# Up-projection in 32x32 tiles, and a new order of work in the domain stage

## What was changed

The hidden rows and the expert output of a block are laid out with four sequences in a row (index h for rows, q within a row) instead of the other way round, so that one copy (`keep`, 128x128) takes the place of `spread`'s four, and no block-diagonal tile and no zeroing load are needed. The up-projection becomes 16 products in 32x32 tiles of the array, four for each of the four feature groups. `residual` is split off `up` and stands one block ahead, with `gate` and `back` between. The loop starts one step earlier. The five `post` products and their copies move from the last windows into the domain loop, one a step. ScalarE normalises first in each step. `response` comes one step earlier, and in the drain `gate` and `strength` of the last block come ahead of the responses. The loads of `dW` come some windows earlier, the bias rows are made from fewer products, and VectorE's order follows.

```diff
--- before.py
+++ after.py
@@ -223,19 +221,15 @@
                 ld(sp, wi[:, w % NWI, :], l1_w[:, 0, bass.ds(e, 1), :].rearrange("p o n -> p (o n)"), f"ld_wi{w % NWI}")
                 after(sp, "mm2_done", w - NWI + 1)
                 ld(sp, wo[:, w % NWI, :], l1_w[:, 1, bass.ds(e, 1), :].rearrange("p o n -> p (o n)"), f"ld_wo{w % NWI}")
-                if w == 6:
-                    sp.wait_ge(s["zeros_done"], 1)
-                    ld(sp, eobd[:, :, :, :, :].rearrange("p g h q o -> p (g h q o)"), zeros[:, :], "eobd_zero")
-                if w == 12:
+                if w == 9:
 
                     sp.wait_ge(s["dG_done"], 16)
                     ld(sp, dw_dram, dG[:, :], "dwd_done")
-                if w == 16:
+                if w == 13:
                     sp.wait_ge(s["dwd_done"], 16)
-                if 16 <= w < 16 + Q:
-                    q = w - 16
-                    ld(sp, dW[A * q:A * q + A, :, :],
-                       dw_dram.rearrange("(h q) (a o) -> q a h o", q=Q, a=A)[q], "dW_done")
+                if w in (13, 17, 21, 25):
+                    h = (w - 13) // 4
+                    ld(sp, dW[A * h:A * h + A, :, :], dw_dram.rearrange("(h n) (a o) -> h a n o", h=H, a=A)[h], "dW_done")
 
...
@@ -412,8 +406,6 @@
             for w in range(W + 1):
                 if 0 <= w - 4 < W:
                     to_order(w - 4)
-                if POST + 1 < w <= POST + 6:
-                    copies(w - POST - 1)
                 if w < W:
 
                     after(act, "mm2_done", w - 1)
@@ -433,7 +425,6 @@
                     act.wait_ge(s["sorted_done"], 1)
                     act.activation(saf[:, 1, :], saf[:, 2, :], ACT.Tanh, scale=0.5).then_inc(s["saf_a"], 1)
             act.wait_ge(s["hb2_done"], 1)
-            act.wait_ge(s["eobd_zero"], 16)
 
             def gate_h1(k):
                 act.wait_ge(s["h1_mm"], k + 1)
@@ -448,13 +439,11 @@
                 act.activation(stg[:, :], bk[7][:, 64:65], ACT.Tanh, bias=hb2[:, :], scale=0.5)\
                    .then_inc(s["tanh_done"], 1)
 
-            def spread(i):
+            def keep(i):
 
                 act.wait_ge(s["eo_mm"], i + 1)
-                after(act, "up_done", i)
-                for q in range(Q):
-                    last = act.activation(eobd[A * q:A * q + A, :, :, q, :], blocks(q), ACT.Copy)
-                last.then_inc(s["eobd_done"], 1)
+                after(act, "up_done", i - 1)
+                act.activation(eo[:, i % 2, :], bk[1][:, 0:H * S], ACT.Copy).then_inc(s["eo_done"], 1)
 
             def hidden(i):
                 act.wait_ge(s["down_done"], i + 1)
@@ -479,25 +468,33 @@
                    .then_inc(s["x2T_done"], 1)
 
 
-            for t in range(-1, NQ + 4):
-                if t == 1:
-                    to_order(W - 1)
-                if 0 <= t < NQ:
-                    spread(t)
-                if 0 <= t - 4 < NQ:
+            for t in range(-2, NQ):
+                if t >= 1:
+                    normalize(t - 1)
+                if 0 <= t + 1 < NQ:
+                    keep(t + 1)
+                if t + 2 < NQ:
+                    hidden(t + 2)
+                if t <= 2:
+                    copies(t + 3)
+                if t < 1:
+                    to_order(W - 1 + t)
+                if t >= 4:
                     gate_tanh(t - 4)
-                if 0 <= t + 1 < NQ:
-                    hidden(t + 1)
-                if t < 1:
-                    to_order(W - 2 + t)
-                if t == -1:
-                    copies(5)
-                if 0 <= t - 2 < NQ:
-                    x2_T(t - 2)
-                if 0 <= t - 3 < NQ:
+                if t >= 3:
                     gate_h1(t - 3)
-                if 0 <= t - 1 < NQ:
-                    normalize(t - 1)
+                if t >= 1:
+                    x2_T(t - 1)
+            z = NQ - 1
+            gate_tanh(z - 3)
+            gate_h1(z - 2)
+            normalize(z)
+            gate_tanh(z - 2)
+            x2_T(z)
+            gate_h1(z - 1)
+            gate_tanh(z - 1)
+            gate_h1(z)
+            gate_tanh(z)
 
         @block.vector
         def _(dve):
...
@@ -585,7 +582,10 @@
                                   const(m, rows_).rearrange("p (k o) -> p k o", o=1).broadcast_to([rows_, NB, 7]), ALU.mult)\
                    .then_inc(s["of_slot_done"], 1)
             dve.tensor_scalar(order[:, :], const("slots")[:, 0:B], at[:, 0:1], at[:, 2:3], ALU.subtract,
-                              ALU.is_equal).then_inc(s["order_done"], 1)
+                              ALU.is_equal)
+            dve.tensor_scalar(order_t[:, :, :].rearrange("b h (i q) -> b i h q", q=Q),
+                              const("slots")[:, 0:B].rearrange("b (i h q) -> b i h q", h=H, q=Q), at[:, 0:1], at[:, 2:3],
+                              ALU.subtract, ALU.is_equal).then_inc(s["order_done"], 1)
             dve.wait_ge(s["ld_ids2"], 16)
             dve.tensor_copy(e2f[:, 0:1], e2c_i[:, :]).then_inc(s["e2f_a"], 1)
             dve.wait_ge(s["e2f_a"], 1)
...
@@ -763,25 +767,22 @@
                 dve.wait_ge(s["shift_done"], 1)
 
             for t in range(NQ):
-                if t >= 3:
-                    pool_sum(t - 3)
+                statistics(t)
+                variance(t)
+                if t >= 2:
+                    pool_sum(t - 2)
+                if t >= 1:
+                    scale(t - 1)
                 if t >= 4:
                     strengths(t - 4)
-                if t >= LAG:
-                    finish(t - LAG)
-                statistics(t)
-                variance(t)
-                if t >= 1:
-                    scale(t - 1)
+                    finish(t - 4)
             z = NQ - 1
-            pool_sum(z - 2)
             strengths(z - 3)
-            finish(z - 4)
             pool_sum(z - 1)
+            finish(z - 3)
+            strengths(z - 2)
             scale(z)
             shift(z)
-            strengths(z - 2)
-            finish(z - 3)
             pool_sum(z)
             finish(z - 2)
             strengths(z - 1)
...
@@ -936,10 +938,9 @@
 
                 pe.wait_ge(s["sorted_done"], 1)
                 pe.wait_ge(s["xT_done"], 3)
-                for q in range(Q):
-                    cols = slice(64 + A * q, 64 + A * q + A)
-                    mm(bk[7][0:B // Q, cols], oh2r[:, q:B:Q], dbt, start=True, stop=False)
-                    last = mm(bk[7][0:B // Q, cols], oh2r[:, q:B:Q], det, start=False, stop=True)
+                for h in range(H):
+                    cols = slice(64 + A * h, 64 + A * h + A)
+                    last = mm(bk[7][0:B // H, cols], oh2r[:, h, :], dsum[:, :], start=True, stop=True)
                 last.then_inc(s["bias_mm"], 1)
 
             x_turn(0)
...
@@ -964,42 +965,42 @@
                     pe.wait_ge(s["sorted_done"], 1)
                 if 0 <= w - 1 < W:
                     to_tokens(w - 1)
-                if w == 6:
+                if w == 7:
                     bias_rows()
-                if POST < w <= POST + 5:
-                    post(w - POST)
 
             def down(i):
                 pe.wait_ge(s["x1T_done"], min(W, (QB * (i + 1) + E1 * (Q - 1)) // Q))
                 after(pe, "hid_done", i)
                 if i == 0:
                     pe.wait_ge(s["gelu_done"], W * IC)
-                v = x1T[:, :, SO * QB * i:SO * QB * (i + 1)].rearrange("p g (h q o) -> p g h q o", q=Q, o=SO)
-                for q in range(Q):
-                    last = mm(bk[0][A * q:A * q + A, 0:H * S].rearrange("p (h g o) -> p g h o", h=H, g=G), dwt,
-                              v[:, :, :, q, :], start=True, stop=True)
+                for h in range(H):
+                    a0 = SO * (QB * i + Q * h)
+                    last = mm(bk[0][A * h:A * h + A, 0:H * S].rearrange("p (g k) -> p g k", g=G), dwt,
+                              x1T[:, :, a0:a0 + SO * Q], start=True, stop=True)
                 last.then_inc(s["down_done"], 1)
 
             def expert(i):
                 if i == 0:
 
-                    pe.wait_ge(s["dW_done"], 16 * Q)
+                    pe.wait_ge(s["dW_done"], 16 * H)
                     pe.wait_ge(s["brow3_done"], 16)
                     pe.wait_ge(s["in_group_done"], 1)
                 pe.wait_ge(s["hid_done"], i + 1)
-                after(pe, "eobd_done", i)
+                after(pe, "eo_done", i)
+                for h in range(H):
+                    rows = slice(A * h, A * h + A)
+                    mm(bk[1][rows, 0:H * S], brow3[:, i, rows], in_group[:, :, :, :].rearrange("k g q o -> k (g q o)"),
+                       start=True, stop=False)
                 for q in range(Q):
-                    rows = slice(A * q, A * q + A)
-                    mm(bk[1][rows, 0:H * S], brow3[:, i, rows], in_group[:, :, :].rearrange("k g s -> k (g s)"), start=True,
-                       stop=False)
-                for h in range(H):
-                    for q in range(Q):
```

(83 more changed lines are left out.)

## What the kernel has to compute

```python
hidden = gelu(x @ down_W.T + down_b)                     # 128 -> 32
hidden = where(valid, hidden @ expert_W[idx].T + expert_b[idx], hidden) + domain_emb[idx]
x = layernorm(hidden @ up_W.T + up_b + x) * ln_gamma + ln_beta
strength = sigmoid(relu(x.mean(1) @ gate_w1.T + gate_b1) @ gate_w2.T + gate_b2) * sigmoid(safety) * knob
out = x + strength[:, None] * ((x @ basis) @ basis.T[:, :R] @ resp_w.T + resp_b + safety_bias)
```

## The kernel as it stood

| | |
|---|---|
| time, median of 3 runs | 165.42 us (164.46 to 165.44) |
| the profiled execution: its own time / its span | 166.79 us / 164.9 us |
| busy: PE, DVE, ACT, POOL | 146.2, 112.5, 106.5, 98.0 us |
| 121 to 126 us: PE, ACT busy of 5.00 | 4.09, 4.88 us |
| 136 to 141 us: PE, ACT busy of 5.00 | 4.59, 4.00 us |
| 151 to 156 us: PE busy of 5.00, granted clock | 4.38 us, 0.55 |
| up-projections begin (timeline) | 115.74, 118.80, 122.49, ..., 130.00, 134.10, 138.50, 143.26 us |
| response of one block (timeline) | 0.38 + 1.05 us |

### Its profile

The page is one execution under the profiler, slowest core; times in us unless marked ns, Lnnn a source line. Parts: engine busy times, 40 slices in busy tenths (PEclk is TensorE's granted clock), DMA queues, the critical chain, the costliest instruction groups (busy, mean ns, idle before and its releaser), DMA issues. The chain is left out here.

```text
span 164.9 us, 4726 instructions
## 1 busy us (share of the span) xinstructions
PE 146.2 (89%) x1447; PEld 133.4 (81%) x1447; DVE 112.5 (68%) x532; ACT 106.5 (65%) x333; POOL 98.0 (59%) x199
## 2 busy tenths in 40 slices
PE   6899999989999959899999998999889889984970
PEld 2589999889998958799999997986667777874960
DVE  0776588878887876669878887433357878667730
ACT  3052685936879765587887866475689998856310
POOL 5152368886879785677887773213256655778342
PEclk9955799999999999999999999999999999998576
DMA  4568598996998999858787777200000001011222
GB/s 89 220 171 302 175 325 269 312 318 195 276 330 262 245 227 289 280 178 292 256 278 249 232 247 230 70 0 0 4 0 4 4 4 64 13 57 64 107 100 114
DMA packets 18299, 28.24 MB, mean 171 GB/s; under 512 B 6441, under 2 KB 6882, under 8 KB 18274
## 3 DMA queue, kind: packets, MB, share of 16 engines
q1 hardware_dynamic: 16220, 22.16, 43.1%
q0 software_dynamic: 1584, 5.24, 9.9%
q10 hardware_dynamic: 470, 0.53, 1.1%
HBM read 25.02 MB, written 2.65 MB: 168 GB/s over the span
## 5 line engine op out<-in xcount | busy, mean ns | idle before, releaser
L868 PE MATMUL bank<-xT,wi 128*128 128x128 f32 x304 | 41.8, 281 | 3.1 <-DMA wi<-in_l_w 3.1
L423 ACT ACTIVATE hT<-bank,vecW 128x128 f32<-128x128 f32 x152 | 43.0, 372 | 2.0 <-PE bank L868 2.0
L882 PE MATMUL bank<-wo,hT 128*128 128x128 f32 x304 | 42.2, 282 | 0.0
L868 PEld LDWEIGHTS bank<-xT,wi 128*128 128x128 f32 x304 | 37.6, 195 | 4.4 <-DMA wi<-in_l_w 4.1
L882 PEld LDWEIGHTS bank<-wo,hT 128*128 128x128 f32 x304 | 36.9, 192 | 0.4
L280 POOL TENSOR_TENSOR gsv<-Zp,phalf 64x1 f32<-64x1 f32 x32 | 22.8, 713 | 20.7 <-DVE Zp L637 20.5
L408 ACT ACTIVATE x1T<-bank,vecW 128x128 f32 x38 | 17.4, 458 | 26.2 <-PE bank L890 26.2
L292 POOL TENSOR_TENSOR rstd<-ve,mhalf 128x1 f32<-128x1 f32 x38 | 20.9, 551 | 3.2
L606 DVE SCALAR_TENSOR_TENSOR xr<-xg,tr,xr 128x128 f32<-128x128 f32 x40 | 16.6, 428 | 3.4 <-ACT xr L369 3.4
L633 DVE BATCH_NORM_STATS2 bst<-bank 128x6 f32<-128x128 f32 x38 | 10.9, 288 | 9.4 <-PE bank L882 9.3
L652 DVE TENSOR_SCALAR y<-bank,mv,rstd 128x128 f32<-128x128 f32 x38 | 15.2, 399 | 0.6 <-POOL rstd L292 0.6
(11 more groups left out here) (212 smaller groups left out, 279.1 us busy)
## 6 DMA issues: line engine op xcount, KB each, us to landing
wi<-in_l_w SPq DMA_DIRECT2D x38, 256.0 KB, 4.0
wo<-in_l_w SPq DMA_DIRECT2D x38, 256.0 KB, 3.6
prm<-in_params SPq DMA_DIRECT2D x1, 852.5 KB, 5.7
dw_by_batch<-dG SPq DMA_DIRECT2D x1, 512.0 KB, 4.7
dW<-dw_by_batch SPq DMA_DIRECT2D x4, 128.0 KB, 6.8
eobd<-zeros SPq DMA_DIRECT2D x1, 256.0 KB, 3.7
cst<-in_const_f ACTq DMA_DIRECT2D x1, 193.5 KB, 5.7
cst<-in_const_f ACTq DMA_DIRECT2D x1, 182.0 KB, 2.6
```

What stands on the lines that cost most here:

```text
L423: act.activation(hT[:, w % 2, c * NP:(c + 1) * NP], half(w, c), ACT.Gelu, bias=vecW[:, c, w:w + 1]).then_inc(s["gelu_done"], 1)
L868: last = mm(half(w, c), wi[:, w % NWI, c * D:(c + 1) * D], xT[:, w, :], start=True, stop=True)
L882: last = mm(OT[w % 3][:, 0:NP], hT[:, w % 2, c * NP:(c + 1) * NP], wo[:, w % NWI, c * D:(c + 1) * D], start=False, stop=(c == IC - 1))
```

## On the chip

The edit saved 5.7% of the run time.

The changed kernel takes 155.92 us (median of four, 154.70 to 156.07) against 165.43 us: the ratio is 0.9427, 95% interval 0.9357 to 0.9498, a gain of 9.5 us where 3.7 us were forecast, and below the low end of the range. The profiled execution took 155.93 us with a span of 154.1 us, 10.8 us less than the span of 164.9 us before; that one took 166.79 us, 1.4 us above the median, so the differences of the traces add up to more than 9.5 us.

What follows compares the result with a forecast made beforehand. In the window stage TensorE sets the pace; in the domain stage no single engine does, two banks turn round. 165.4 - 2.2 (small products) + 0.5 (domain loop) - 2.0 (tail) = 161.7 us, range 158.0 to 166.0.

Steps and rivals of the forecast that it cites:

- the drain: Tail of the domain stage: four responses left instead of five (1.4 us), last gate no longer waiting (0.6 us); 2 us gained.
- the small products: End of the window stage: five products cost about 2.9 us; moved to the domain stage, 2.2 us of gain kept.
- the sum's account of the domain stage: Domain stage: 0.5 us lost over its blocks, 2.0 us gained in its tail.
- ScalarE's wait before normalising: Domain stage: normalising is ready 1.6 us before ScalarE begins it; the wait goes with the new order.
- The tiles: Up-projection on TensorE: 32 tile instructions at about 57 ns cost 1.8 us a block, against 1.15 us for eight full ones.
- Normalising first: ScalarE, domain stage: the 1.6 us wait goes and 1.1 us a block comes back, less about 0.3 us for one copy.
- The other side: Domain stage: 32x32 tiles overlap worse, 1 us more a block on TensorE, 8 us lost, about 169.7 us; slower 0.12.

## Review

### Why the prediction was wrong

**The main cause of the gain** of 9.5 us is one that the prediction did not see. In the kernel before, VectorE had an older block's final sum (its response added to its tokens) ahead of a newer block's statistics. In the three last blocks the statistics began 2.0 to 2.8 us after their up-projection had ended, and from the last up-projection to its transpose TensorE was busy only 6.0 of 8.9 us. With statistics first on VectorE, and on GpSimd the block's reciprocal square root ahead of an older block's store, and nothing else changed in the kernel before, the domain stage (first down-projection to the end) went from 52.1 to 47.2 us in the profiled execution; the whole change brings it to 46.9 us. In time that kernel gained 1.9% by the ratio, about 3.1 us, so part of the 4.9 us is not seen there. VectorE's order alone is not enough: with it the time was 164.78 us, since the root then waited for the store, and began 4.8 us after the statistics. In the kernel before the store had cost it nothing: the root began 1.5 us after the statistics, as in the changed kernel. (GpSimd's order alone was not tried.) The changed kernel has statistics first on VectorE and, by taking the response one step earlier, has the older sum done before GpSimd comes to its store. Its new orders hang together: with VectorE's old order put back the time was 164.05 us, all of the gain lost, but partly by another wait, for a tanh that ScalarE computes behind normalising. The second cause is the one that was forecast, the small products (2.9 us net in the traces).

**The step that failed** is the sum's account of the domain stage: 0.5 us lost in the loop and 2.0 us gained in the drain. Measured: 0.6 us gained from the first down- to the last up-projection, with one response more inside, and 4.6 us gained behind it. The prediction followed only ScalarE's wait before normalising (1.6 us) and reckoned the drain by the work left in it, four responses instead of five. But with the two orders alone, where five are left, 4.3 of these 4.6 us are there. The prediction did not ask why the statistics of the last block began 2.8 us after their input was there, though VectorE's reordering was in the diff. The lost time also had a second price: TensorE was busy 0.27 us from 148 to 150 us, and its granted clock was 0.50, the lower of its two levels, from 152 to 158 us. From the last transpose to the end both kernels have three responses and the same 39 matmul records; these kept TensorE busy 7.43 us, at a mean granted clock of 0.63, and 4.89 us in the changed kernel, at 0.97. So 2.5 of the 5.2 us, which were no part of the sum, came with the clock.

**The tiles** were priced by scaling 32-column products to 128 columns: 57 ns an instruction, 1.8 us a block, 0.65 us dearer than the full ones. They took 34 ns, 1.08 us a block; in the changed kernel with the full products put back, those took 8.7 us over the stage against 8.6 us. The scaling took the short products' time as if it grew in step with their columns. The Trainium skill, "TensorEngine Tiling (Array Packing)", Key Properties, says that different tiles can load weights and multiply in parallel; the trace agrees: 32 tile instructions took the time of eight full ones. What this part did bring was the single copy: 6.2 us of ScalarE's time in eight blocks, 1.5 us of the domain stage, and about 2.0 us of the kernel's time (157.90 us with the full products and their four copies put back).

**Normalising first** took away only part of the wait (1.2 us were left of 1.6, behind the transposed copy), and by itself it is no gain: with it undone in the changed kernel the time is 169.22 us, because the new order on TensorE then makes it wait for a copy that stands behind an up-projection.

**The small products** came as forecast, a little larger: 2.2 us after a cost in the domain stage was the forecast; with them put back in the last windows the kernel took 158.75 us, and the traces give 3.6 us gained and 0.7 us paid.

**The window stage ahead of the small products** had no term, and no gain of time is shown for it. The bias rows lost 2.0 us there between windows 6 and 8, at the same place in kernels that have the old rows (7.11, 7.09 and 6.76 us), and gone in the changed one (5.12 us); whether the fewer products or the later window did it was not tried. Between windows 14 and 34, where the dW loads were moved, the two traces differ by 2.9 us, but with the loads back in their old windows the time was 155.60 us. Against both stands a start that was 2.95 us later at window 3, and differs between executions: 23.62, 23.82 and 24.78 us with the old window stage, 25.06 to 26.76 us with the new one. With VectorE's order alone changed in the kernel before, window 34 began at 96.81 us, no later than in the changed kernel (97.00 us).

**The other side** that was named, tiles that overlap badly, did not come.

### What to carry to other kernels

Before adding up busy times, take the last block of a pipeline and ask of each engine how long after its input it began; a queue that holds older work with a long wait of its own, ahead of work on the chain, can cost more than any instruction in it (here 2.0 to 2.8 us a block, against 0.75 us for the older sum). When such a wait is moved on one engine, look which other engine has the same older work in its queue, since the wait may only change its place. Orders on several engines that belong together are judged together: here one order alone brought nothing (164.78 us), another undone alone lost more than the whole gain (169.22 us), and a pair brought 4.9 of the 5.2 us of its stage. And an empty stretch late in a kernel has to be priced with the granted clock behind it.

### What the runs showed of the hardware that was not expected

In the first windows of the changed kernel TensorE ran at half its pace while the granted clock read full. Its timeline, and the window that holds the second of these groups:

```profile
18.34 2.08 PE L869 MATMUL bank<-xT,wi 128*128 128x128 f32 x8
...
20.50 2.06 PE L869 MATMUL bank<-xT,wi 128*128 128x128 f32 x8
...
24.13 1.06 PE L869 MATMUL bank<-xT,wi 128*128 128x128 f32 x8
```

```profile
20.00:22.00 2.00, 2.00 (x11) 2.00 (x11) 1.26 (x9) 1.85 (x7) 0.75 (x4) 1.00 0.97 322
```

Eight products take 2.06 us up to 22 us and 1.06 us from 24 us on, the ratio of the two clock levels, with 1.00 in the clock's column and TensorE busy all along. In the kernel before, the second group of window products took 1.14 us, and the column read 0.50 from 10 to 18 us. The Trainium skill, "TensorE: Matmul & The Clock Gate", Part 1, warns that the gate's trace events have been seen to be unreliable on trn2; this trace agrees, and the durations are the better witness. Why the changed kernel reached full pace later stays open; it is part of the 2.95 us lost at the start. It is not the code alone: in the changed kernel with the small products put back, whose first windows are the same, the column read 0.50 from 8 to 20 us and window 3 began at 25.06 us instead of 26.57.
